# Matmuls without a use in eight idle stretches of TensorE ahead of the first full slot

### What does this kernel compute?

```python
# first step: a low-rank adapter per sample, then its autocorrelation
B_req, A_req = B[adapter_ids], A[adapter_ids]              # 16 x 1024, 1024 x 16
y = einsum('bnr,bor->bno', einsum('bni,bri->bnr', x, B_req), A_req)
f = rfft(y); corr = irfft(f * conj(f))
weights, delay = top_k(corr, 6)                            # int(log(1024)) = 6
x = x + sum_k softmax(weights)[k] * roll(y, -delay[k])
# second step: 64 x 64 mixing per sample, then a dense layer with 8 experts of rank 16
m = einsum('bct,bcd->bdt', x, W[condition])
combine = top-2 of softmax(m @ W_router.T), normalised
x = x + m @ W_base.T + b_base + 2 * einsum(combine * (m @ A_e), B_e)
```

### Which lines change?

A tile of ones is written by VectorE's first instruction into the first two of the eight parts of `aw`, which are written over by the real weights later. A helper on TensorE then runs n float32 matmuls of 128 x 128 by 128 x 256 from that tensor into `h_ps`, whose results nobody reads. It is called ahead of eight places of the prologue, with 14, 3, 7, 5, 6, 3, 7 and 7 matmuls, 52 in all. The first call waits for the ones; the others wait for nothing. The last five calls come after the real weights have been written to `aw`, and use those.

```diff
+        ones = sem("ones")
...
+            aw_flat = aw[:, :, :].rearrange("p k c -> p (k c)")
...
+            def keep_busy(n):
+
+                for _ in range(n):
+                    pe.matmul(h_ps[:, 0:2 * P], aw[:, 0, 0:P], aw_flat[:, 0:2 * P], start=True, stop=True)
+
+            pe.wait_ge(ones, 1)
+            keep_busy(14)
             pe.wait_ge(ident_in, 16)
             a_transposed(0)
+            keep_busy(3)
             x_transposed(0, 0)
             x_transposed(0, 1)
+            keep_busy(7)
             b_transposed(0, row[4], o_ps)
             fold_transposed(0)
...
             w_transposed(2)
+            keep_busy(5)
             a_transposed(1)
             x_transposed(1, 0)
...
             fold_transposed(1)
+            keep_busy(6)
             w_transposed(4)
             pe.wait_ge(ft_out, 2)
             bs_transposed()
+            keep_busy(3)
             x_transposed(2, 0)
...
             spectrum(2, 2, 0)
+            keep_busy(7)
             pe.wait_ge(bs_l, 1)
             a_spectrum(1, False)
...
             mixed(0)
+            keep_busy(7)
             correlation(2)
...
+            dve.memset(aw[:, 0:2, :], 1.0).then_inc(ones, 1)
             folds_1(dve, 0)
```

### Where does the old version spend its time?

The page is one execution under the profiler, slowest core; times in us unless marked ns, Lnnn a source line. Parts: engine busy times, 40 slices in busy tenths (PEclk is TensorE's granted clock), DMA queues, the critical chain, the costliest instruction groups (busy, mean ns, idle before and its releaser), DMA issues.

```text
span 811.9 us, 14450 instructions
## 1 busy us (share of the span) xinstructions
PE 767.7 (95%) x4828; PEld 655.3 (81%) x4828; DVE 614.1 (76%) x1397; ACT 367.6 (45%) x655; POOL 433.4 (53%) x446
## 2 busy tenths in 40 slices
PE   2975599999999999999999999999999999999997
PEld 1865588888888888888888888888888888888886
DVE  2246896887888788887888788887888788888842
ACT  3455435445554445445554445444554444444311
POOL 0014475575577644675577655674477655555410
PEclk9766899999999999999999999999999999999999
DMA  7749777887888988888887988887978978886621
GB/s 194 240 144 248 259 245 231 269 249 232 270 262 243 271 251 247 270 245 245 268 263 248 265 270 247 256 245 224 287 251 248 269 246 264 253 257 206 207 79 52
DMA packets 65662, 193.20 MB, mean 238 GB/s; under 512 B 13549, under 2 KB 23181, under 8 KB 62613
## 3 DMA queue, kind: packets, MB, share of 16 engines
q0 software_dynamic: 23040, 83.90, 35.3%
q1 hardware_dynamic: 31988, 72.93, 31.0%
q10 hardware_dynamic: 10560, 35.47, 11.2%
HBM read 117.55 MB, written 50.33 MB: 207 GB/s over the span
## 4 chain that ended last, share of the span: by engine, by line
PE 82%; DVE 6%; DMA 5%; ACT 2%; issue 2%; SPq 1%; POOL 1%; ACTq 0%; POOLq 0%; DVEq 0%
PE o_ps L522 45%; PE h_ps L661 7%; PE x_ps L650 6%; PE c_ps L522 5%; DMA rolled<-y_d,off 4%; PE t_ps L596 3%; PE t_ps L619 3%; PE x_ps L547 3%; PE x_ps L529 2%; PE t_ps L606 2%; PE t_ps L626 2%; DVE row L1099 2%; PE t_ps L522 1%; DVE eo_lo L1040 1%; PE t_ps L612 1%
## 5 line engine op out<-in xcount | busy, mean ns | idle before, releaser
L1296 POOL DMA_INDIRECT rolled<-y_d,off x160 | 166.1, 1038 | 288.4 <-DVE row L1099 163.2
L1099 DVE SCALAR_TENSOR_TENSOR row<-rolled,weight,row 128x1024 f32<-128x1024 f32 x160 | 224.9, 1405 | 15.4 <-DMA rolled<-y_d,off 9.2
L522 PE MATMUL o_ps<-wt_hi,x_hi 128*128 128x512 f32 x512 | 216.4, 423 | 0.6 <-ACT o_ps L915 0.6
L522 PE MATMUL o_ps<-wt_lo,x_hi 128*128 128x512 f32 x512 | 202.6, 396 | 0.0
L522 PE MATMUL o_ps<-wt_hi,x_lo 128*128 128x512 f32 x512 | 201.9, 394 | 0.0
L522 PEld LDWEIGHTS o_ps<-wt_hi,x_hi 128*128 128x128 f32 x512 | 96.4, 188 | 25.9 <-issue 5.7
L522 PEld LDWEIGHTS o_ps<-wt_hi,x_lo 128*128 128x128 f32 x512 | 96.2, 188 | 23.1
L522 PEld LDWEIGHTS o_ps<-wt_lo,x_hi 128*128 128x128 f32 x512 | 96.7, 189 | 15.7
L1319 POOL TENSOR_TENSOR turn<-turn 128x256 f32<-128x256 f32 x64 | 97.2, 1538 | 2.6
L661 PE MATMUL h_ps<-aw,turn 128*128 128x136 f32 x512 | 65.6, 282 | 0.0
L650 PEld LDWEIGHTS x_ps<-mix,row 128*128 128x128 f32 x512 | 62.0, 192 | 2.7
(11 more groups left out here) (167 smaller groups left out, 1409.8 us busy)
## 6 DMA issues: line engine op xcount, KB each, us to landing
y_d<-y ACTq DMA_DIRECT2D x64, 512.0 KB, 3.6
row<-in_x SPq DMA_DIRECT2D x32, 512.0 KB, 7.6
out<-row SPq DMA_DIRECT2D x32, 512.0 KB
adapter<-g_hi SPq DMA_DIRECT2D x62, 256.0 KB
adapter<-g_lo SPq DMA_DIRECT2D x31, 256.0 KB
r<-in_L_cond_A SPq DMA_DIRECT2D x60, 64.0 KB, 3.7
r<-in_L_cond_B SPq DMA_DIRECT2D x56, 64.0 KB, 5.4
rolled<-y_d,off POOLq DMA_INDIRECT x160
```

Source lines behind the costliest of these rows:

```text
L522: last = pe.matmul(dst, a, b, start=start and n == 0, stop=stop and n == len(todo) - 1, skip_group_check=seeded_dst)
L1099: dve.scalar_tensor_tensor(rows[:, :], from_buffer[:, :], weight[:, n:n + 1], rows[:, :], ALU.mult, ALU.add).then_inc(sum_step, 1)
L1296: pool.indirect_dma_start(out=rolled[at % RB][:, :], out_offset=None, in_=y2_d[u], in_offset=bass.IndirectOffsetOnAxis(ap=off[s % 2][:, n: ...
```

### What were the times without the change?

| what | value |
|---|---|
| median of 3 runs | 810.97 us (808.81 to 812.83) |
| the profiled execution | 813.78 us, span 811.9 us |
| TensorE matmul (PE) busy | 767.7 us, 95% of the span |
| VectorE (DVE) / ScalarE (ACT) / GpSimd (POOL) busy | 76% / 45% / 53% |
| PE busy by fortieths of the span, in tenths | 2975599999999999999999999999999999999997 |
| granted TensorE clock by fortieths, in tenths of full | 9766899999999999999999999999999999999999 |
| TensorE's share of the chain that ended last | 82% |

### What did the forecast say?

TensorE, busy almost without a gap from the first full slot, bounds the span, so only an earlier prologue end helps. Terms of 3.7, 1.1, 1.5, 1.0 and perhaps 0.9 us give about 8 us: 803 us, 796.5 to 809.5.

### Did it help?

New time over old: 0.9944, so faster.

The changed kernel takes 806.97 us in the median of 19 executions, the kernel before 811.77 us in as many: 4.8 us less. The ratio is 0.9944, 95% interval 0.9923 to 0.9965, which is 2.8 to 6.3 us. One of the 19 executions took 4354.48 us, and the ratio compares the others with those of before.

A forecast was written before the change was run, and what follows sets the result against it.

The forecast's parts named there:

- The cause: Prologue gaps of TensorE: added matmuls remove no work or wait, only raise the clock of real work behind; faster 0.67.
- The price of a filler: One added matmul in a prologue gap: 0.43 us at the high clock, 0.87 us if the clock stays low.
- most groups fit their gaps: Prologue: at 0.43 us a matmul, most of the counts fit the gaps they are put into.
- The low stretch: From 33 to 44 us, behind work without a gap: left as is; up to 4 us more if the clock stays up.
- the sum: Gains on the prologue's chain of waits, with perhaps 0.9 us from the correlation of the tile before: about 8 us.
- the last two terms of the sum: Around the first full slot: correlation ahead, 2.90 to 1.43, 1.5 us; projection behind, 2.82 to 1.85, 1.0 us.
- the chain of waits: Prologue: TensorE waits for ScalarE, VectorE and transfers; work on this chain, run faster, was counted as time won.
- some gain may end in waits for VectorE: Second half of the prologue: VectorE is 70 to 80% busy, so some of the rest may end in waits for it.
- the other terms: Prologue: four transpose blocks 3.7 us, even half of the second spectrum 1.1 us, correlation of the tile before perhaps 0.9 us.

The follow-up runs named there:

- the last five groups alone: Changed kernel without its first three groups of added matmuls, only those from 41 us on kept: 806.83 us, ratio 0.993 to the kernel before.

### Why was the prediction right in its direction and range, and too large by its last terms?

**The cause was right.** The forecast was 803 us, 8 us less than before; the medians differ by 4.8 us. It said that matmuls in the gaps raise the clock for the real work behind them, and so the prologue ends earlier. The main cause of the 4.8 us is that clock: with the gathers halved, which frees the time of the loop's own waits, the kernel took 809.2 us before, 803.28 us with the change, and 819.49 us with the same 52 matmuls over 32 rows, which left the clock low in the first four gaps. The granted clock from 60 to 80 us went from 0.66 to 1.00, and eight transposes from 1.97 to 1.04 us. The Trainium skill (TensorE: Matmul & The Clock Gate, section "What's actually happening") says that the throttled clock is the default and activity releases it; the trace agrees, with eight transposes of 1.07 us at 10.97 us behind the first 14 matmuls, where they had taken 1.94 us.

**The price of a filler was right.** 0.43 us at the high level and 0.87 us at the low one had been estimated. Over 32 rows at the low level 14 took 12.31 us, 0.88 us each. Over 128 rows at the high level seven took 3.19 us, 0.46 us each; the first 14 took 8.86 us, part at either level. The forecast had most groups fit their gaps, and all but one did. The five ahead of the second adapters' transposes came out of the low stretch and took about 3.5 us in a gap of 2.66 us; the transposes behind them, 0.93 us faster, paid for that.

**The low stretch was right.** It was left out of the sum as work without a gap; with the change the clock is 0.50 from 31 to 40 us, with TensorE busy throughout.

**The step that failed: the last two terms of the sum.** The forecast put the correlation ahead of the first full slot (1.5 us) and the projection behind it (1.0 us) on the path, because the chain of waits ran through both. Their sizes were right: from the start of that correlation to the first base matmul it took 6.78 us before and 4.37 us after, 2.4 us less. But VectorE's list ran beside them with almost no slack: two splits, two additions, the delays of tile 2 and the router, and then the mask (`eo<-t_ps,const`) for which TensorE has to wait. VectorE's timeline, before, then after:

```profile
108.85 0.29 DVE L1140 TENSOR_TENSOR eo<-t_ps,const 128x128 f32<-128x128 f32 x1
```

```profile
96.36 0.69 DVE L1075 MAX8 val<-c_ps 128x8 f32<-128x512 f32 x1
...
97.88 1.81 DVE L1079 TENSOR_SCALAR in_even<-idx 128x3 f32<-128x3 uint32 x1
...
102.12 0.29 DVE L1157 TENSOR_TENSOR eo<-t_ps,const 128x128 f32<-128x128 f32 x1
```

The mask comes 6.73 us earlier, which is the lead that TensorE had when the correlation began (98.92 against 92.20 us, 6.72 us). What it won after that turned into the wait of 2.08 us. With halved gathers and without the group that fills the gap ahead of the correlation the kernel took 803.59 us, with it, on another chip, 803.28 us. The forecast had said that some gain may end in waits for VectorE, and gave that no price. It took VectorE to be 70 to 80% busy in the second half of the prologue; before the change the stretches of 10 us from 50 to 100 us had 65, 70, 50, 80 and 81%. What counted was not this share but the list that ended last. Without the two terms the sum is 5.7 us, and with halved gathers 5.9 us were measured. That they agree to 0.2 us is partly luck: the runs behind the two medians scatter by 4.0 and 1.5 us, and the other terms were not tried one by one.

**The 8 us of the traces.** The first full slot starts 8.13 us earlier, as the sum said, which looks like a hit and is not one. Of these, 2.25 us were gone when the mask had come (9.13 us at the first base matmul, 6.88 us at the step behind the mask). And single executions differ: the profile of the kernel before with halved gathers, whose first full slot starts at 101.69 us, belongs to the slowest of ten executions, 2.1 us above their median.

**What stays open.** With whole gathers the medians differ by 4.8 us, with halved ones by 5.9 us. Whether that last microsecond goes to gathers that land late in the loop isn't resolved: the interval of the first, 2.8 to 6.3 us, holds both, and from the third full slot to the last the kernel with the last five groups alone took 643.27 us, the one before 643.34 us. The rise of TensorE's clock in the kernel before was seen at different moments, but its spread over many executions wasn't measured by itself.

### What carries over to other kernels?

Matmuls without a use in the gaps of TensorE pay only where the clock really rises behind them, and where no other engine's list ends beside the work that gets faster; read both in the trace, and ask of each gap who has the next step ready and when. Count a gain on TensorE up to the lead of the engine that it will next wait for, and no further. Where the times of single executions differ by several microseconds, take away what scatters them (here half the bytes of the gathers) in both kernels, and compare those.

### What did the runs show of the hardware that was not expected?

The clock fell with TensorE at work: in the changed kernel it was idle for 0.24 us between 20 and 31 us, and from 31 to 40 us the granted clock was 0.50, with PE busy for all 9.00 us. The Trainium skill (TensorE: Matmul & The Clock Gate, section "HAM oscillation — how this bites in real kernels") ties the fall to idle gaps; here it came with none longer than 0.24 us, and the measurement decides. What stood ahead of it was transposes of 128 and of 8 columns in turn and then matmuls over 32 rows.

The moment at which the clock rises differs between executions of the same instructions: eight transposes near 24 us took 1.80 us in the kernel before and 1.09 us in the one with the last five groups alone, whose added matmuls all stand behind 41 us; by then the first was 3.3 us behind. The Trainium skill (TensorE: Matmul & The Clock Gate, section "What's actually happening") says that the point of the rise varies from run to run; the two traces agree.

An addition of a rolled row on VectorE, 1.29 us in the median, took 3.70 and 3.92 us in the changed kernel and 3.90 us in the one with the last five groups alone. Each time a split on GpSimd of 2.38 us began inside it, and the two lengths add up to 3.67 us. A VectorE instruction of three columns on the way to the mask, 0.17 us in the median, took 1.81 us before and after the change, and it too ran beside this split. So a list on VectorE is read together with what GpSimd does at that moment; no run moved the split.
